# Rounding two of eight channel tiles on POOL instead of ACT and DVE, and storing the last rows one by one

## The chip, the cores and the metric

One core of one Trainium2 chip runs the kernel. The metric is the device time of one execution in microseconds; three runs give the median. Five engines work at once, each through its own list of instructions in order: PE multiplies matrices, DVE (vector), ACT (scalar) and POOL do elementwise work, SP issues the transfers. They wait for one another on semaphores that are written out by hand in the kernel.

## The reference

The block takes four sequences of 1024 rows by 256 channels and 77 context rows for each. In short:

```python
def block(x, ctx):                                       # x (4, 1024, 256), ctx (4, 77, 256)
    a = attention(layernorm(x), ctx, ctx)                # 16 heads of 64, softmax over 77 keys,
    x = x + tanh(g_xattn) * a                            # with residual and a layernorm of its own
    h = bit_linear(layernorm(x), w1)                     # 256 -> 1024
    h = silu(depthwise_conv(h, width=3) + conv_b)
    return x + tanh(g_ffn) * bit_linear(h, w2)           # 1024 -> 256

def bit_linear(v, w):                                    # int8 rows, ternary weights
    s = 127 / clip(max(abs(v), axis=-1), 1e-5)
    return (clip(round(v * s), -128, 127) / s) @ ternary(w).T
```

The change concerns the second `bit_linear`: the 1024 hidden channels of a row are multiplied by the row's scale, rounded to whole numbers and handed as bfloat16 to the down projection.

## The kernel before

Each batch is 8 tiles of 128 rows; the hidden layer lies transposed, channels on the partitions, as 8 tiles of 128 channels by 1024 rows (`Z`, f32). The kernel is a pipeline over batches: a batch's 8 attention tiles run in 8 slots; in slots 2 to 5 of the next batch its hidden layer and convolution run, and in slots 0 and 1 of the batch after that its hidden tiles are quantised and projected down. So in the first slots of batch `b` (2 or 3) the hidden tiles of batch `b - 2` are quantised. Batch 2's hidden tiles are quantised in the drain behind the last attention slot, while the last batch's hidden layer already starts; the last batch (`B - 1`) goes in two halves of 512 rows at the very end.

Quantising a batch begins when ACT has copied the scales, spread over all partitions, into `zmax` (line 791). Of the eight tiles, six (`QUANT_DVE`, 0 to 5) are multiplied by DVE, which writes int8 and so rounds (`quantise`, line 1234), and ACT widens them to bfloat16 in `qT` (`widen`, line 799). The int8 data lie in rows of `Z` that are free, tile 0's in the place of `qT`'s tile 7. Tiles 6 and 7 (`QUANT_POOL`) are multiplied by POOL (`scaled`, line 541), and ACT rounds them in two passes: one adds the constant 12582912 (`magic`, line 802), one subtracts it and writes bfloat16 (line 804). `WIDEN` is the order of the eight on ACT. PE's `down` (line 1699) waits until all eight are done; from the third row group on it also waits for `result` (line 1241), in which DVE takes a group out of PSUM, scales it and adds it to `X`.

In these first slots POOL has other work around `scaled`: `normalised_row` (line 528) makes the next attention input, `gated` (lines 555 to 570) finishes an attention tile with its residual into `X`, which SP, DVE's `row_stats` (line 1068) and ACT need, `dequantised_rows` (line 535) prepares the hidden layer's input, `normalise` (line 549) divides the softmax terms. DVE runs `softmax_max`, the quantisations, `row_stats` and the results in a fixed order; ACT's `value_rows` (line 706) copies, which PE's next transposes need, stand behind five of the widenings. In the drain POOL runs tile 6, `gated` of row tile 6, tile 7, `gated` of row tile 7.

For the last batch DVE multiplies all eight tiles of each half (`last_quantise`, line 1193) and ACT widens them (`last_widen`, line 786). For the second half PE goes through the tiles one by one as they come (line 1839). At the end SP stores each half of the last batch in one transfer of 512 KB (`store`, line 464).

Of the kernel before, what the change touches and what calls it, by code (L numbers as in the profile page):

```python
# [5 lines left out]
def flamingo_gated_block(  # L6
# [38 lines left out]
    P = 128  # L45
# [18 lines left out]
    CONSTS = 9  # L64
# [9 lines left out]
    WIDEN = [0, 6, 1, 2, 7, 3, 4, 5]  # L74
# [9 lines left out]
    with stack:  # L84
# [48 lines left out]
        minus_magic = sb("minus_magic", [P, 1])  # L133
# [137 lines left out]
        last_maxed = sem("last_row_maxima")  # L271
        zmaxT = sem("zmax_transposed")
# [159 lines left out]
        def _(sp):  # L432
# [41 lines left out]
            for h in range(2):  # L474
                store(B - 1, h)
            for h in range(2):
                sp.wait_ge(out_stored[h], 16 * B)
# [3 lines left out]
        def _(pool):  # L481
# [4 lines left out]
            pool.memset(minus_magic[:, :], -MAGIC).then_inc(consts, 1)  # L486
# [126 lines left out]
            dequantised_rows(B - 1, 1)  # L613


        @block.scalar
        def _(act):
# [124 lines left out]
            def middle(f, j):  # L742

                if f:

                    wait(act, qT_ready, f - 1, max(WIDEN.index(k) for k in (j, min(j + 1, NF - 1))), NF)
# [17 lines left out]
            def last_middle(h, j):  # L764

                n = h * NF + j
                if h == 0:
                    wait(act, qT_ready, B - 2, max(WIDEN.index(k) for k in (j, min(j + 1, NF - 1))), NF)
# [12 lines left out]
            def last_widen(h, j):  # L781
                n = h * NF + j
# [10 lines left out]
            def widen(f, j):  # L793

                if j == WIDEN[0]:
                    wait(act, ffn_out, f - 1, NT - 1, NT)
                if j in QUANT_DVE:
                    wait(act, z_quant, f, QUANT_DVE.index(j), len(QUANT_DVE))
                    nc.scalar.activation(qT[:, j, :], z8(j), ACT.Copy).then_inc(qT_ready, 1)
                    return  # L800
                wait(act, z_scaled, f, QUANT_POOL.index(j), len(QUANT_POOL))
                nc.scalar.activation(Z[:, z_row(j), :], Z[:, z_row(j), :], ACT.Identity, bias=magic[:, :]).then_inc(z_round, 1)
                wait(act, z_round, f, QUANT_POOL.index(j), len(QUANT_POOL))
                nc.scalar.activation(qT[:, j, :], Z[:, z_row(j), :], ACT.Identity, bias=minus_magic[:, :]).then_inc(qT_ready, 1)

            def first_slot(b):
# [10 lines left out]
                if b >= 2:  # L817
                    widen(b - 2, WIDEN[0])
# [5 lines left out]
                if b >= 2:  # L824
                    widen(b - 2, WIDEN[1])
                value_block(b, 7)
                if b >= 2:
                    for n in range(2, 5):
                        widen(b - 2, WIDEN[n])
                value_rows(b, 8)  # L830
                value_rows(b, 9)
                if b >= 2:
                    widen(b - 2, WIDEN[5])
                    widen(b - 2, WIDEN[6])
                p_copy(b, 0, 0)
                if b >= 2:
                    widen(b - 2, WIDEN[7])
# [69 lines left out]
            widen(B - 2, WIDEN[0])  # L907
            widen(B - 2, WIDEN[1])
            for n in range(3):
                u_high(B - 1, n)  # L910
            widen(B - 2, WIDEN[2])
            last_middle(0, 0)
            widen(B - 2, WIDEN[3])
            widen(B - 2, WIDEN[4])
            last_middle(0, 1)
            widen(B - 2, WIDEN[5])
            last_middle(0, 2)
            widen(B - 2, WIDEN[6])
            widen(B - 2, WIDEN[7])
# [23 lines left out]
            for j in range(4, NF):  # L943
                last_widen(0, j)
            last_scale_out(1)
            for j in range(NF):
# [4 lines left out]
        def _(dve):  # L951
# [470 lines left out]
            for j in range(NF):  # L1422
# [5 lines left out]
                if j >= 5:  # L1428
                    for n in range(3 * (j - 5), min(3 * (j - 4), NF)):
# [6 lines left out]
            for j in range(NF):  # L1436
# [6 lines left out]
        def _(pe):  # L1443
# [242 lines left out]
            def down(f, t):  # L1686

                if f == B - 1:
                    wait(pe, z_scale_sb, f, 0, 1)
                    wait(pe, qT_ready, f, NF - 1, NF)  # L1690
                elif f == B - 2 or t < 2:
                    wait(pe, z_scale_sb, f, 0, 1)
                    wait(pe, qT_ready, f, NF - 1, NF)
# [142 lines left out]
            for j in range(NF):  # L1836
                wait(pe, qT_ready, B - 1, NF + j, NF)
# [30 lines left out]
```

## Time and profile before

| | us |
|---|---|
| median of 3 runs | 616.37 (614.82 to 617.16) |
| the profiled execution | 617.83 |
| its span, first to last instruction | 616.0 |
| mean granted TensorE clock | 0.956 of full |
| PE busy | 523.3 |
| DVE busy | 464.4 |
| ACT busy | 424.4 |
| POOL busy | 296.6 |

Times in the rows below are from the span's start. A busy sum tells how much an engine does in all, not which wait ends a stage; for that the timeline of each stage is read engine by engine, and the chain of waits that ended last.

### The profile page before, as it was taken

To read this page: it belongs to the slowest core of one execution; us is meant where nothing else is said; L and a number is where in the kernel's file an instruction comes from. 1 tells how busy PE (TensorE), PEld (TensorE's weight loads), DVE (VectorE), ACT (ScalarE), POOL (GpSimd) and SP (SyncE) were. 2 spreads that over 40 slices of the span, in tenths; PEclk is the share of its full clock that TensorE was granted. 3 is DMA by queue.
4 is the path that set the end of the run, shared out by engine and by line. 5 is a ranking of instruction groups with operands and counts; after the bars stand their busy time and mean duration, and the time that the engine had idled before them with its cause. 6 is when DMAs were issued, how large, how long until landed. Compare 5 with 4: busy or idle time off the path is not lost.

```text
span 616.0 us, 9276 instructions
## 1 busy us (share of the span) xinstructions
PE 523.3 (85%) x2783; PEld 435.9 (71%) x2783; DVE 464.4 (75%) x1031; ACT 424.4 (69%) x1514; POOL 296.6 (48%) x336
## 2 busy tenths in 40 slices
PE   3968998699989998897999987998999886678965
PEld 2756877478868877685888866876888765556753
DVE  0263746555557999998678999986789999748886
ACT  1245674467788877778978877789698767575553
POOL 2042477853557545549365555485545463740000
PEclk9978998899999999999999999998999999869979
DMA  7700000100010000000210010001200000002002
GB/s 260 239 1 1 2 1 2 35 1 1 1 35 2 0 19 17 2 2 0 69 36 1 1 36 1 1 0 36 70 1 1 2 0 1 0 1 70 1 0 69
DMA packets 13098, 15.62 MB, mean 25 GB/s; under 512 B 1442, under 2 KB 12025, under 8 KB 13049
## 3 DMA queue, kind: packets, MB, share of 16 engines
q1 hardware_dynamic: 13049, 15.03, 7.2%
q8 instruction: 23, 0.38, 0.2%
q14 instruction: 26, 0.21, 0.1%
HBM read 10.83 MB, written 4.19 MB: 24 GB/s over the span
## 4 chain that ended last, share of the span: by engine, by line
DVE 41%; PE 36%; ACT 15%; issue 6%; DMA 1%; SPq 0%; DVEq 0%; ACTq 0%
PE pS L1594 7%; ACT E L715 6%; PE pS L1581 6%; DVE Z L1199 5%; DVE Z L1150 4%; DVE smax L1091 4%; DVE Z L1157 4%; DVE Z L1215 4%; PE pH L1699 3%; DVE tanh_buf L1215 3%; PE pS L1535 3%; PE pT L1547 2%; PE pH L1622 2%; PE pT L1565 2%; PE pS L1641 2%
## 5 line engine op out<-in xcount | busy, mean ns | idle before, releaser
L715 ACT ACTIVATE E<-pS,smax 128x77 f32<-128x77 f32 x512 | 161.0, 355 | 22.7 <-DVE smax L1091 21.2
L549 POOL TENSOR_TENSOR E<-E,srec 128x462 f32<-128x462 f32 (+1 forms) x96 | 85.1, 898 | 165.4 <-DVE srec L1096 165.4
L1594 PE MATMUL pS<-vo_sb,pT_sb 128*128 128x256 f32 x640 | 155.0, 383 | 2.1 <-ACT pT_sb L672 2.1
L1594 PEld LDWEIGHTS pS<-vo_sb,pT_sb 128*128 128x128 f32 x640 | 117.5, 191 | 19.2 <-ACT pT_sb L672 4.8
L715 ACT ACTIVATION_READ_ACCUMULATOR E<-pS,smax 128x1 f32 x512 | 120.6, 236 | 0.0
L1581 PE MATMUL pS<-qk_hi,xT_hi 128*128 128x462 f32 (+1 forms) x192 | 76.2, 400 | 5.6 <-DVE xT_lo L1042 5.1
L672 ACT ACTIVATE pT_sb<-pT 128x512 f32<-128x512 f32 (+1 forms) x96 | 52.5, 547 | 29.9 <-PE pT L1565 29.8
L1581 PE MATMUL pS<-qk_lo,xT_hi 128*128 128x462 f32 (+1 forms) x192 | 67.7, 356 | 0.0
L1091 DVE TENSOR_REDUCE smax<-pS 128x6 f32<-128x462 f32 (+1 forms) x96 | 54.8, 573 | 16.6 <-PE pS L1581 16.4
L1565 PE MATMUL pT<-ident,E 128*128 128x128 f32 x320 | 53.1, 281 | 16.7 <-ACT vo_sb L706 5.8
L1565 PEld LDWEIGHTS pT<-ident,E 128*128 128x128 f32 x320 | 40.3, 144 | 31.2 <-ACT pT_sb L672 9.4
L1581 PE MATMUL pS<-qk_hi,xT_lo 128*128 128x462 f32 (+1 forms) x192 | 52.9, 357 | 0.0
L1622 PE MATMUL pH<-uT_hi,w1T 128*128 128x512 f32 x96 | 43.3, 451 | 9.0 <-DVE Z L1157 8.1
L528 POOL TENSOR_SCALAR xn<-x_rows,mv,rstd 128x256 f32<-128x256 f32 x32 | 49.7, 1553 | 1.0 <-DVE y L1103 0.9
L753 ACT ACTIVATE Z<-pH,vecs,cw 128x512 f32<-128x512 f32 x48 | 37.3, 790 | 16.7 <-PE pH L1622 16.1
L1581 PEld LDWEIGHTS pS<-qk_hi,xT_hi 128*128 128x128 f32 x192 | 37.4, 195 | 10.3 <-DVE xT_lo L1042 7.0
L1547 PE MATMUL pT<-wo_sb,v_blk 128*128 128x256 f32 x136 | 35.7, 403 | 5.8 <-DVE xT_lo L1042 3.0
L1581 PEld LDWEIGHTS pS<-qk_lo,xT_hi 128*128 128x128 f32 x192 | 37.4, 195 | 2.4
L1622 PE MATMUL pH<-uT_lo,w1T 128*128 128x512 f32 x96 | 37.8, 394 | 0.0
L1581 PEld LDWEIGHTS pS<-qk_hi,xT_lo 128*128 128x128 f32 x192 | 35.5, 193 | 3.2
L1547 PEld LDWEIGHTS pT<-wo_sb,v_blk 128*128 128x128 f32 x136 | 25.5, 198 | 14.5 <-DVE vo_sb L1058 5.6
L1157 DVE SCALAR_TENSOR_TENSOR Z<-pH,cw,Z 128x512 f32<-128x512 f32 (+1 forms) x48 | 34.4, 729 | 0.0
(191 smaller groups left out, 1127.5 us busy)
## 6 DMA issues: line engine op xcount, KB each, us to landing
x_rows<-in_x SPq DMA_DIRECT2D x8, 512.0 KB, 3.5
out<-X SPq DMA_DIRECT2D x8, 512.0 KB, 2.9
Z<-in_L_xattn_Wk SPq DMA_DIRECT2D x1, 1024.0 KB, 7.3
Z<-in_L_xattn_Wv SPq DMA_DIRECT2D x1, 1024.0 KB, 8.0
Z<-in_L_xattn_Wq SPq DMA_DIRECT2D x1, 1024.0 KB, 9.2
wo_sb<-in_L_xattn_Wo SPq DMA_DIRECT2D x1, 1024.0 KB, 6.7
Z<-in_L_ffn_w SPq DMA_DIRECT2D x1, 1024.0 KB, 7.5
X<-in_L_ffn_w SPq DMA_DIRECT2D x1, 1024.0 KB, 9.7
```

The lines of the kernel that those rows point to most:

```text
L528: pool.tensor_scalar(xn[:, t % NX, 1:1 + D], x_rows[:, t, :], mv[:, 0, t, 0:1], rstd[:, 0, t:t + 1], ALU.subtract, ALU.mult).then_inc(xn_r ...
L549: pool.tensor_tensor(e, e, r, ALU.mult).then_inc(probs_ready, 1)
L672: nc.scalar.activation(pT_sb[:, k0:k0 + nk, :].rearrange("p k r -> p (k r)"), t_bank(("p", b, t, c))[:, 0:nk * P], ACT.Copy).then_inc(p_co ...
L715: last = nc.scalar.activation(E[:, t % 2, h * NK:(h + 1) * NK], pS[:, g, at:at + NK], ACT.Exp, bias=smax[:, t % 2, h:h + 1], accum_out=ssu ...
L1091: nc.vector.tensor_reduce(smax[:, t % 2, heads(g)], pS[:, g, 0:w].rearrange("p (h k) -> p h k", k=NK), AX, ALU.max, negate=True).then_inc( ...
L1157: nc.vector.scalar_tensor_tensor(Z[:, z_row(j), a:e], pH[:, a + 1:e + 1], cw[:, j, 2:3], Z[:, z_row(j), a:e], ALU.mult, ALU.add).then_inc( ...
L1215: nc.vector.tensor_reduce((tanh_buf if half else zmax)[:, c], Z[:, rows, c].rearrange("p j s -> p s j"), AX, ALU.max, apply_absolute_value ...
L1547: last = nc.tensor.matmul(t_bank(use)[:, 0:D], v_blk[:, j % NV, at:at + P], wo_sb[:, j, :], start=(j == js[0]), stop=(j == js[-1]))
L1565: last = nc.tensor.transpose(tile_of(t_bank(use), k, P), tile_of(E[:, t % 2, :], k0 + k, P), ident[:, :])
L1581: last = nc.tensor.matmul(pS[:, g, 0:w], rows, keys_[:, m, c0:c0 + w], start=(n == 0), stop=(n == 5))
L1594: last = nc.tensor.matmul(pO[:, 0:D], pT_sb[:, k0 + k, :], vo_sb[:, k0 + k, :], start=(k0 + k == 0), stop=(k0 + k == NKT - 1))
L1622: last = nc.tensor.matmul(pH[:, h * BANK:(h + 1) * BANK], w1T[:, m, j * P:(j + 1) * P], part[:, m, h * HALF:(h + 1) * HALF], start=(m == 0 ...
```

## The change

For tiles 6 and 7 ACT's two passes go. POOL does them itself after its multiplication, in one instruction with two constants that adds 12582912, subtracts it and writes bfloat16 into `qT`; for tile 7 it waits until ACT has widened tile 0, whose int8 data lie there. ACT's widenings are now only tiles 0 to 5 in order. In the last batch, where DVE multiplied and ACT widened all eight tiles, POOL takes tiles 6 and 7 of both halves in the same way (`last_scaled`, new): DVE quantises 2, 2 and 2 tiles in the first half where it did 3, 3 and 2, and six instead of eight in the second; PE takes the second half's tiles in the order 0, 1, 2, 6, 3, 4, 7, 5. The last four row tiles are stored one at a time, each when its result is done. A constant and its memset go.

```diff
 def scaled(f, j):
     wait(pool, z_scale_sb, f, 0, 1)
     pool.tensor_tensor(Z[:, z_row(j), :], Z[:, z_row(j), :], zmax[:, :], ALU.mult).then_inc(z_scaled, 1)
+    wait(pool, z_scaled, f, j - 6, 2)
+    if j == QUANT_POOL[0]:
+        wait(pool, ffn_out, f - 1, NT - 1, NT)
+    else:
+        wait(pool, qT_ready, f, 0, len(QUANT_DVE))
+    pool.tensor_scalar(qT[:, j, :], Z[:, z_row(j), :], MAGIC, -MAGIC, ALU.add, ALU.add).then_inc(z_round, 1)
+
+def last_scaled(h, j):
+    n = 2 * h + j - 6
+    wait(pool, z_scale_sb, B - 1, h, 1)
+    pool.tensor_tensor(Z[:, z_row(j), half(h)], Z[:, z_row(j), half(h)], zmax[:, half(h)], ALU.mult)\
+        .then_inc(last_scaled_s, 1)
+    pool.wait_ge(last_scaled_s, n + 1)
+    if n == 0:
+        wait(pool, ffn_out, B - 2, NT - 1, NT)
+    pool.tensor_scalar(qT[:, j, half(h)], Z[:, z_row(j), half(h)], MAGIC, -MAGIC, ALU.add, ALU.add)\
+        .then_inc(last_rounded, 1)
...
 def widen(f, j):
-    wait(act, z_scaled, f, QUANT_POOL.index(j), len(QUANT_POOL))
-    nc.scalar.activation(Z[:, z_row(j), :], Z[:, z_row(j), :], ACT.Identity, bias=magic[:, :]).then_inc(z_round, 1)
-    wait(act, z_round, f, QUANT_POOL.index(j), len(QUANT_POOL))
-    nc.scalar.activation(qT[:, j, :], Z[:, z_row(j), :], ACT.Identity, bias=minus_magic[:, :]).then_inc(qT_ready, 1)
+    wait(act, z_quant, f, j, len(QUANT_DVE))
+    nc.scalar.activation(qT[:, j, :], z8(j), ACT.Copy).then_inc(qT_ready, 1)
...
-    for n in range(3 * (j - 5), min(3 * (j - 4), NF)):
+    for n in range(2 * (j - 5), 2 * (j - 4)):
         last_quantise(0, n)
...
-for h in range(2):
-    store(B - 1, h)
+store(B - 1, 0)
+for t in range(NT // 2, NT):
+    wait(sp, res_done, B - 1, t, NT)
+    sp.dma_start(out_v[B - 1, :, t, :], X[:, (B - 1) % 2, t, :]).then_inc(out_stored[1], 16)
```

## Rows read from the trace of the kernel before

**Rows 1.** The page: busy time by engine, and the chain that ended last

```profile
PE 523.3 (85%) x2783; PEld 435.9 (71%) x2783; DVE 464.4 (75%) x1031; ACT 424.4 (69%) x1514; POOL 296.6 (48%) x336
...
DVE 41%; PE 36%; ACT 15%; issue 6%; DMA 1%; SPq 0%; DVEq 0%; ACTq 0%
```

**Rows 2.** Groups by line and shape: xcount, busy us, mean ns, idle before

```profile
L528 POOL TENSOR_SCALAR xn<-x_rows,mv,rstd 128x256 f32<-128x256 f32 x32 | 49.7, 1553 | 1.0 <-DVE y L1103 0.9
L559 POOL TENSOR_SCALAR y<-y,y_rstd 128x256 f32<-128x256 f32 x32 | 31.7, 989 | 3.4
L535 POOL TENSOR_SCALAR u<-u,aback 128x256 f32<-128x256 f32 x32 | 15.1, 487 | 26.0 <-ACT u L731 26.0
L487 POOL MEMSET k_blk<- 128x1232 f32 x1 | 1.1, 1127 | 0.0
...
L804 ACT ACTIVATE qT<-Z,minus_magic 128x1024 bf16<-128x1024 f32 x6 | 6.9, 1149 | 0.2
L802 ACT ACTIVATE Z<-Z,magic 128x1024 f32<-128x1024 f32 x6 | 6.9, 1143 | 0.7 <-POOL Z L541 0.7
```

**Rows 3.** Timeline of POOL, batch 2's first slots: start, length (us), instruction, xcount

```profile
276.94 6.69 POOL L541 TENSOR_TENSOR Z<-Z 128x1024 f32<-128x1024 f32 x2 [2.49 <-ACT Z L791]
283.62 1.86 POOL L535 TENSOR_SCALAR u<-u,aback 128x256 f32<-128x256 f32 x4
285.44 3.50 POOL L549 TENSOR_TENSOR E<-E,srec 128x462 f32<-128x462 f32 x3
...
291.77 1.52 POOL L559 TENSOR_SCALAR y<-y,y_rstd 128x256 f32<-128x256 f32 x1
...
294.59 0.73 POOL L570 TENSOR_TENSOR X<-x_rows,y 128x256 f32<-128x256 f32 x1
```

**Rows 4.** Timeline of DVE, same stretch: quantisations, row statistics, first result

```profile
278.44 2.98 DVE L1234 TENSOR_TENSOR Z<-Z 128x1024 int8<-128x1024 f32 x1
...
285.15 1.40 DVE L1234 TENSOR_TENSOR Z<-Z 128x1024 int8<-128x1024 f32 x1
...
290.03 3.88 DVE L1234 TENSOR_TENSOR Z<-Z 128x1024 int8<-128x1024 f32 x3
...
295.81 0.42 DVE L1068 BATCH_NORM_STATS2 stats<-X 128x6 f32<-128x256 f32 x1
...
299.35 0.48 DVE L1241 SCALAR_TENSOR_TENSOR X<-pH,deq,X 128x256 f32<-128x256 f32 x1 [2.05 <-PE pH L1699]
```

**Rows 5.** Timelines of ACT and PE, same stretch: tile 0 widened; PE's wait

```profile
278.94 1.09 ACT L799 ACTIVATE qT<-qT 128x1024 bf16<-128x1024 int8 x1
...
293.28 0.66 PE L1565 MATMUL pT<-ident,E 128*128 128x128 f32 x4 [2.89 <-ACT vo_sb L706]
```

**Rows 6.** Timelines of DVE and POOL in the drain

```profile
530.02 3.26 DVE L1234 TENSOR_TENSOR Z<-Z 128x1024 int8<-128x1024 f32 x1
...
536.23 0.79 POOL L570 TENSOR_TENSOR X<-x_rows,y 128x256 f32<-128x256 f32 x1
...
538.03 0.41 DVE L1068 BATCH_NORM_STATS2 stats<-X 128x6 f32<-128x256 f32 x1
...
538.37 1.59 DVE L1145 TENSOR_TENSOR last_lo<-pS,last_hi 128x512 fp32r<-128x512 f32 x3
```

**Rows 7.** Timeline, last batch's first half: the scale row, a triple of quantisations

```profile
584.66 0.60 ACT L779 ACTIVATE Z<-pH 128x512 f32<-128x512 f32 x1 [2.44 <-PE pH L1665]
...
587.41 1.89 DVE L1193 TENSOR_TENSOR z_last<-Z 128x512 int8<-128x512 f32 x3
```

**Rows 8.** Timeline of the tail: quantisations, widenings, the last store

```profile
605.01 4.90 DVE L1193 TENSOR_TENSOR z_last<-Z 128x512 int8<-128x512 f32 x8 [0.65 <-ACT Z L779]
605.74 4.84 ACT L786 ACTIVATE qT<-z_last 128x512 bf16<-128x512 int8 x8 [0.76 <-DVE z_last L1193]
...
612.65 0.37 SPq L464 DMA_DIRECT2D out<-X  x1
```

**Rows 9.** Transfers from 590 to 620 us: rate in 40 equal slices

```profile
GB/s 0 0 0 0 0 0 0 0 0 0 0 0 0 0 0 0 0 22 0 0 195 350 154 0 0 0 0 0 0 0 0 195 350 154 0 0 0 0 0 0
```

More of the change, by code:

```diff
@@ L271, in flamingo_gated_block @@
         last_maxed = sem("last_row_maxima")
+        last_scaled_s = sem("last_rows_scaled")
+        last_rounded = sem("last_rows_rounded")
         zmaxT = sem("zmax_transposed")
@@ L371, in vo_done, with rows_free, quantised @@
                 wait(eng, vo_dve, b, i, NKT - len(VO_ACT))
+        def rows_free(eng, f, j):
+            if j in QUANT_POOL:
+                wait(eng, z_round, f, j - QUANT_POOL[0], len(QUANT_POOL))
+            else:
+                wait(eng, qT_ready, f, min(j + 1, len(QUANT_DVE) - 1), len(QUANT_DVE))
+        def quantised(eng, f):
+            wait(eng, qT_ready, f, len(QUANT_DVE) - 1, len(QUANT_DVE))
+            wait(eng, z_round, f, len(QUANT_POOL) - 1, len(QUANT_POOL))
         def silu_done(eng, f, j):
@@ L613, in _ @@
             dequantised_rows(B - 1, 1)
+            for h in range(2):
+                for j in QUANT_POOL:
+                    last_scaled(h, j)
         @block.scalar
@@ L744, in middle @@
                 if f:
-                    wait(act, qT_ready, f - 1, max(WIDEN.index(k) for k in (j, min(j + 1, NF - 1))), NF)
+                    rows_free(act, f - 1, j)
                 if j == NF - 1 and f < B - 1:
@@ L767, in last_middle @@
                 if h == 0:
-                    wait(act, qT_ready, B - 2, max(WIDEN.index(k) for k in (j, min(j + 1, NF - 1))), NF)
+                    rows_free(act, B - 2, j)
                 wait(act, hid_done, B - 1, n, 2 * NF)
@@ L824, in first_slot @@
                 if b >= 2:
-                    widen(b - 2, WIDEN[1])
+                    widen(b - 2, 1)
                 value_block(b, 7)
                 if b >= 2:
-                    for n in range(2, 5):
-                        widen(b - 2, WIDEN[n])
+                    widen(b - 2, 2)
                 value_rows(b, 8)
@@ L942, in _ @@
             last_silu(1, NF - 1)
-            for j in range(4, NF):
+            for j in (4, 5):
                 last_widen(0, j)
             last_scale_out(1)
-            for j in range(NF):
+            for j in QUANT_DVE:
                 last_widen(1, j)
@@ L1435, in _ @@
                 result(B - 1, t)
-            for j in range(NF):
+            for j in QUANT_DVE:
                 last_quantise(1, j)
@@ L1835, in _ @@
             last_scale_broadcast(1)
-            for j in range(NF):
-                wait(pe, qT_ready, B - 1, NF + j, NF)
+            for n, j in enumerate((0, 1, 2, 6, 3, 4, 7, 5)):
+                if j in QUANT_POOL:
+                    pe.wait_ge(last_rounded, len(QUANT_POOL) + j - 5)
+                else:
+                    wait(pe, qT_ready, B - 1, len(QUANT_DVE) + j, len(QUANT_DVE))
                 for t in range(NT // 2, NT):
                     last = nc.tensor.matmul(down_bank(B - 1, t)[:, 0:D], qT[:, j, t * P:(t + 1) * P],
-                                            w2T[:, j, :], start=(j == 0), stop=(j == NF - 1))
-                    if j == NF - 1:
+                                            w2T[:, j, :], start=(n == 0), stop=(n == NF - 1))
+                    if n == NF - 1:
                         last.then_inc(ffn_out, 1)
```

45 lines of the change are left out of this document (19 added, 26 removed).

## Prediction

> **What bounds the kernel now.** I read the page first: DVE carries 41% of the chain that ended last, PE 36%, ACT 15%; POOL is on none of it, and is busy 48% of the span [rows 1]. The reader should see that ACT, which the change relieves, carries little of the chain, and POOL, which it loads, none yet. An average hides stages, so I then read the timeline engine by engine in the four places the change touches: the first two slots of batches 2 and 3 (one pattern, 127 us apart), the drain after the last attention row, the first half of the last rows, and the tail.
>
> In the first slots (batch 2) POOL works without a gap from the arrival of the scale row: two multiplications, four dequantised rows, three normalisations, one normalised row and the gated row 7 of the batch before, which ends at 295.32 [rows 3]. DVE wants that row at 295.81 for its statistics, ahead of the softmax maximum and the results [rows 4]; so POOL has 0.49 us of slack. After that DVE idles 2.05 us for PE until the first result at 299.35 [rows 4]. PE in turn idled 2.89 us until 293.28 for a copy by ACT, which stood behind ACT's four rounding passes [rows 5]. These three numbers are the core of the forecast: what ACT could give back (at most 2.89 us), and how late POOL may be (0.49 + 2.05 = 2.54 us) before the results, and with them the down projection's third row group, come later than now.
>
> **Part 1, what ACT loses.** Per batch it drops two passes for each of two tiles: 2 x (1143 + 1149) ns = 4.6 us [rows 2], three times. In the first slots PE's wait of 2.89 us is the only thing on the path that this shortens.
>
> **Part 2, what POOL gains: the unknown price T.** Twice per batch POOL adds a one-input pass over 1024 columns with two constants, writing bfloat16. No row shows this form. Nearest is the dequantisation, two arithmetic steps on 256 columns, first operand a constant: 487 ns [rows 2]. Four times that is 1.9 us. If only the columns grow, at a memset's pace (1127 ns for 1232 columns, 0.9 ns each, [rows 2]), it is 0.49 + 768 x 0.9 ns = 1.2 us. But two other one-input forms on 256 columns take 989 and 1553 ns [rows 2]; four times the dearest is 6.2 us. I exclude a negative price, as work is added to one queue. I take 1.5 us, the middle of the two readings of the nearest row, and keep 1.2 to 6.2 for the range.
>
> POOL's queue behind the new passes: in the first slots the dequantised rows, the normalisations that PE's next transposes want, and the gated row. The wait on tile 0's widening, new for the second tile, costs nothing: that widening ends at 280.03 [rows 5], before POOL's first multiplication is over. Twice 1.5 us makes the gated row 3.0 us later, 2.54 of which are slack: +0.45. A collision comes on top. DVE's quantisations read two tiles of SBUF, and so do POOL's multiplications, and they exclude each other: one quantisation took 2.98 us and another 3.26, against 3.88 for three (1.29 each), each time beside one multiplication [rows 4, 6]; the difference, 2.0 us, is the multiplication itself, and the 3.35 us it shows [rows 3] include a quantisation ahead of it. Moved later by the passes, POOL meets the third quantisation (285.15) and the last three (from 290.03) with other instructions than now: between 0 and one quantisation, 1.2 us, more. I take half: +1.0 per batch, +2.0 for two (from 2 x -0.1 at T = 1.2 to 2 x +9.9 at 6.2).
>
> A one-input pass holds DVE up for less than its own length: one of 1.52 us stood among those three quantisations, and they still took 1.29 each, its own end coming later instead (its mean is 989 ns, so it waited some 0.5 us) [rows 2 to 4]. The Trainium skill, page "SBUF — State Buffer", section "SBUF: two separate sides", says that a GpSimd instruction reading SBUF and a DVE instruction with two SBUF inputs exclude each other for the whole instruction; the two-input rows agree (3.26 us), the one-input row shows less. By the page's rule each pass would cost DVE its full T, some 0.4 us more in the tail than I count.
>
> **Part 3, the drain.** POOL rounds tile 6 ahead of the gated row 6, and that row ended at 537.02; DVE's statistics of it end just before 538.37, where the low parts of the transposed rows start, and PE's last hidden layer waits for these [rows 6]. So there is 1.0 us of slack against T = 1.5, and the third quantisation is held up by the pass besides, up to 1.0: +0.5 to +1.5, I take +1.0. The second pass delays the gated row 7 by 3.0 in all; DVE reads that one two steps later, and by then runs late itself, so I don't count it twice (without any slack it would be 2.0 more). ACT's 4.6 us are off the path here, since DVE's statistics come first.
>
> **Part 4, first half of the last rows.** DVE quantises 2, 2 and 2 tiles where it did 3, 3 and 2; two of the triples lie on the path (1.89 us each at 587.41 and again 3.25 later), so -2 x 0.63 = -1.26 [rows 7]. POOL starts at 585.26 [rows 7] with multiply, round, multiply, round over 512 columns: 1.1 and 0.8 us each (half of 2.0 plus some start, half of 1.5). It is done near 589.1, so DVE's first pair, due at 587.41, meets the last two: 1.1 to 1.7 us lost. Net -0.2 to +0.5; I take 0.
>
> **Part 5, the tail.** Eight quantisations run without a gap, 4.90 us from 605.01, and ACT and PE follow a step behind [rows 8]. Six take 3.68, saving 1.22. But POOL's two multiplications start at the same scale row and exclude them: 2 x 1.05; the passes hold DVE for part of their length: 2 x 0.65. DVE ends at 605.01 + 3.68 + 2.1 + 1.3 = 612.1 instead of 609.9: +2.2. If only the multiplications exclude, +0.9; if nothing does, -1.2. PE's new order (6 and 7 put between the others) lets POOL's tiles come late, but not DVE's. The last store goes in four of 128 KB. From issue to the end of the span is now 3.35 us, 2.9 of it to landing, for 512 KB [rows 8]. DVE's results come 0.43 us apart and one issue takes 0.37, so the issues keep up, and only the last quarter's transfer is exposed. At the 350 GB/s of the fullest slice [rows 9] 512 KB take 1.5 us and a quarter 0.4, so up to 1.1 us goes; with no gain as the other end I take -1.0, since nothing else is on the queues. Tail: +1.2. One memset less at the start is 0.1 us beside the loads: 0.
>
> **Sum.** +2.0 + 1.0 + 0 + 1.2 = +4.2 us. The profiled execution took 617.83 us (span 616.0), 1.5 above the median of 616.37; it would become 622.0, the median 620.5.
>
> **Rival 1, rounding at the memset's pace.** With T = 1.2 POOL's gated row comes 2.4 later, inside the slack of 2.54, and PE gets part of its 2.89 us back: -0.5 per batch; drain +0.5, first half 0, tail +0.9. Sum +0.4: 616.8, no change. For it: the dequantisation's 487 ns already hold a start cost that four times the columns need not pay four times. Against it: its two neighbours cost two and three times as much. The Trainium skill, page "GPSIMD Engine Reference", section "4.1 Engine selection", has one-input operations on GpSimd at roughly line rate, which would be this rival; the 989 and 1553 ns rows do not show that.
>
> **Rival 2, POOL hides everything and ACT's relief counts.** If passes and quantisations interleave without loss and the gated row stays in its slack, PE regains its wait, say 1.9 of 2.89 in two batches (-3.8), the first half gains its 1.26, the tail 1.2 and 1.0: -7.3, 609. For it: POOL is at 48%, and ACT's copy is what PE waited for. Against it: the 2.98 and 3.26 us rows, and the slack of 0.49.
>
> **Rival 3, the passes cost what the dearest one-input row costs.** T near 4 to 6 us puts POOL 8 to 12 us behind in each batch: from T = 1.3 on each further microsecond costs two per batch. At T = 4: 2 x 5.5 + 3.5 + 1 + 4 = +19.5, 636.
>
> **How the numbers follow.** Forecast 0.42 (618.5 to 625 by its own bounds), rival 1 0.28, rival 2 0.22, rival 3 0.08. About 0.5% (3.1 us) is what a measurement of this kernel can tell from no change. Faster by more than that: rival 2 and a little of rival 1, 0.24. Within: most of rival 1 and the lower end of the forecast, 0.34. Slower: 0.42. The range must reach rival 2 and the forecast's upper bounds; it leaves out rival 3 and the far side of rival 2: 609 to 628.
>
> **What would show it.** A pass over 1024 columns at 1.5 us and over 512 at 0.8. In batches 2 and 3 the gated row some 3 to 4 us later against the first multiplication, DVE waiting for it ahead of the statistics, PE's transposes starting earlier than before but the third down projection later. In the drain the low parts of the transposed rows about 1 us later. In the tail, quantisations that take over 1.2 us beside POOL's multiplications, and a last landing near 2 us. The forecast is wrong if passes are under 1.2 us or over 2, if the quantisations of the tail stay at 0.62 us pitch, or if DVE doesn't wait for the gated row.

## The result and the profile after

The changed kernel took 634.88 us (median of 4 runs, 633.35 to 635.99) against 616.76 us for the kernel before on the same chip: ratio 1.030, 95% interval 1.0278 to 1.0322, 18 us slower. The forecast was 620.5. The result is outside the range on record (609 to 628) and close to rival 3 (636), which had a chance of 0.08.

The page of the kernel after, busy time by engine and the chain that ended last:

```profile
PE 528.7 (84%) x2783; PEld 439.2 (69%) x2783; DVE 467.9 (74%) x1027; ACT 410.9 (65%) x1498; POOL 333.7 (53%) x349
...
DVE 39%; PE 34%; ACT 10%; POOL 8%; issue 6%; DMA 1%; POOLq 0%; SPq 0%; DVEq 0%; ACTq 0%
```

Against [rows 1] ACT's busy sum fell by 13.5 us and POOL's rose by 37.1. POOL, on none of the chain before, now carries 8% of it.

Where the 17.0 us of span went, from the starts of the same instructions in both traces (POOL's first multiplication of batch 2, of batch 3 and of the drain; ACT's copy of the scale row of either half; DVE's last pair of results):

| stage | before | after | difference |
|---|---|---|---|
| start to batch 2's multiplication | 276.94 | 275.09 | -1.85 |
| batch 2's to batch 3's | 127.27 | 133.98 | +6.71 |
| batch 3's to the drain's | 124.60 | 129.55 | +4.95 |
| drain's to the first half's scale row | 55.85 | 62.23 | +6.38 |
| to the second half's scale row | 19.72 | 18.50 | -1.22 |
| to the last pair of results | 7.37 | 10.27 | +2.90 |
| to the end | 4.25 | 3.38 | -0.87 |

The first line holds nothing that the change touches but a memset. In the kernels below that leave POOL's queue ahead of it alone it lies between 273.7 and 276.5. Other stages vary too where nothing in them is changed: batch 3's from 123.2 to 124.7, the drain's from 54.9 to 56.9, scale row to scale row from 19.1 to 19.8 (batch 2's only from 127.2 to 127.3). So single stages are compared, with these spreads in mind, and whole times only with their intervals.

POOL's groups by shape (count, busy us, mean ns of one):

```profile
L559 POOL TENSOR_SCALAR qT<-Z 128x1024 bf16<-128x1024 f32 x6 | 26.9, 4492 | 0.6
...
L547 POOL TENSOR_SCALAR u<-u,aback 128x256 f32<-128x256 f32 x32 | 20.3, 650 | 25.5 <-ACT u L764 25.5
L553 POOL TENSOR_TENSOR Z<-Z 128x1024 f32<-128x1024 f32 x6 | 17.3, 2876 | 6.7 <-ACT Z L824 6.7
...
L570 POOL TENSOR_SCALAR qT<-Z 128x512 bf16<-128x512 f32 x4 | 8.4, 2088 | 0.4
```

The new pass takes 4.49 us over 1024 columns and 2.09 over 512; the prediction had 1.5 and 0.8. What it does in batch 2's first slots, in the timelines of POOL, PE and DVE:

```profile
275.09 3.39 POOL L553 TENSOR_TENSOR Z<-Z 128x1024 f32<-128x1024 f32 x1 [2.50 <-ACT Z L824]
278.57 4.50 POOL L559 TENSOR_SCALAR qT<-Z 128x1024 bf16<-128x1024 f32 x1
283.04 2.37 POOL L553 TENSOR_TENSOR Z<-Z 128x1024 f32<-128x1024 f32 x1
285.50 4.48 POOL L559 TENSOR_SCALAR qT<-Z 128x1024 bf16<-128x1024 f32 x1
289.97 4.49 POOL L547 TENSOR_SCALAR u<-u,aback 128x256 f32<-128x256 f32 x4
294.43 2.53 POOL L579 TENSOR_TENSOR E<-E,srec 128x462 f32<-128x462 f32 x3
...
300.65 0.74 POOL L600 TENSOR_TENSOR X<-x_rows,y 128x256 f32<-128x256 f32 x1
...
276.58 2.98 DVE L1258 TENSOR_TENSOR Z<-Z 128x1024 int8<-128x1024 f32 x1
...
296.45 1.09 PE L1589 MATMUL pT<-ident,E 128*128 128x128 f32 x4 [6.55 <-POOL E L579]
297.18 0.73 PE L1605 MATMUL pS<-qk_hi,xT_hi 128*128 128x462 f32 x1
297.72 0.59 PE L1605 MATMUL pS<-qk_lo,xT_hi 128*128 128x462 f32 x1
...
301.43 0.42 DVE L1092 BATCH_NORM_STATS2 stats<-X 128x6 f32<-128x256 f32 x1 [0.91 <-issue]
...
303.15 3.66 PE L1724 MATMUL pH<-w2T,qT 128*128 128x256 bf16 x32
...
304.23 0.48 DVE L1265 SCALAR_TENSOR_TENSOR X<-pH,deq,X 128x256 f32<-128x256 f32 x1 [1.31 <-PE pH L1724]
```

Counted from POOL's first multiplication, as in [rows 3]: the gated row ends at 26.30 us instead of 18.38, 7.92 later, and DVE waits 0.91 us for it (the profile names no releaser, but the row ends at 301.39 and DVE starts at 301.43). But that row doesn't end the stage, since DVE then waits 1.31 us more for PE. The longer wait is PE's: 6.55 us for the softmax terms that POOL normalises after its passes, where it had waited 2.89 us for ACT [rows 5]. Its transposes start 21.36 us after the multiplication instead of 16.34: +5.02. Then PE runs slowly; the windows view shows the granted clock (the number in front of the DMA share):

```profile
284.30:286.00 1.70, 1.68 (x8) 1.15 (x7) 1.70 (x1) 1.25 (x3) 1.61 (x2) 1.00 0.00 0
...
296.40:300.20 3.80, 3.75 (x13) 3.35 (x14) 0.32 (x1) 2.63 (x10) 3.61 (x5) 0.50 0.00 0
```

For 3.8 us behind the long wait the granted clock is 0.50, the 1.2 GHz level, and a product takes 0.59 us where it took 0.37; before, it stood at 1.00 there. From the transposes to the down projection (303.15) 6.70 us pass instead of 5.00: +1.70. The two make +6.72, the stage's difference.

Batch 3 has the same wait of 6.55 us, and its transposes are as late (21.37 us after the multiplication instead of 16.34). But there the kernel before had lost clock as well: its mean granted clock from the transposes to the down projection was 0.74, and this took 6.58 us, behind a wait of 2.90 us like the one that left the clock at 1.00 in batch 2. The changed kernel takes 6.29 us there. So the clock adds nothing in batch 3, and the stage is 4.95 us longer and not 6.7.

The drain, timelines of POOL, DVE and PE:

```profile
542.10 4.50 POOL L559 TENSOR_SCALAR qT<-Z 128x1024 bf16<-128x1024 f32 x1
...
553.27 4.49 POOL L559 TENSOR_SCALAR qT<-Z 128x1024 bf16<-128x1024 f32 x1
...
550.91 0.42 DVE L1092 BATCH_NORM_STATS2 stats<-X 128x6 f32<-128x256 f32 x1 [3.12 <-issue]
...
551.25 1.60 DVE L1169 TENSOR_TENSOR last_lo<-pS,last_hi 128x512 fp32r<-128x512 f32 x3
...
561.88 0.42 DVE L1092 BATCH_NORM_STATS2 stats<-X 128x6 f32<-128x256 f32 x1 [2.46 <-issue]
...
552.91 0.37 PE L1665 MATMUL pS<-last_hi,w1T 128*128 128x2 f32 x1 [8.49 <-DVE last_lo L1169]
...
564.42 0.37 PE L1665 MATMUL pS<-last_hi,w1T 128*128 128x2 f32 x1 [3.15 <-DVE Z L1194]
```

The low parts start 12.63 us after the multiplication, against 9.56 by [rows 6] (538.37 - 528.81): +3.07. The second wait, for gated row 7, is on the path as well: PE's fourth group of hidden products (564.42) starts 11.51 us after its first ones instead of 9.27, +2.24. The last +1.25 comes between the down projection's second half and the scale row, in stretches where the granted clock is 0.92 and 0.98 instead of 1.00; drains in which nothing is changed differ by more than that. (The three make 6.56; 0.2 is won back between them.)

The tail, timelines of POOL, DVE, PE and the store queue:

```profile
620.03 1.77 POOL L565 TENSOR_TENSOR Z<-Z 128x512 f32<-128x512 f32 x1 [11.90 <-ACT Z L812]
621.88 2.24 POOL L570 TENSOR_SCALAR qT<-Z 128x512 bf16<-128x512 f32 x1
624.10 1.59 POOL L565 TENSOR_TENSOR Z<-Z 128x512 f32<-128x512 f32 x1
625.77 2.24 POOL L570 TENSOR_SCALAR qT<-Z 128x512 bf16<-128x512 f32 x1
...
619.98 6.25 DVE L1217 TENSOR_TENSOR z_last<-Z 128x512 int8<-128x512 f32 x6 [0.65 <-ACT Z L812]
...
628.07 0.39 PE L1867 MATMUL pT<-w2T,qT 128*128 128x256 bf16 x2 [0.74 <-POOL qT L570]
...
629.34 1.81 SPq L488 DMA_DIRECT2D out<-X  x4
```

DVE is done with its six at 626.23 (1.04 us each, 0.61 before [rows 8]). POOL's chain of four ends last, at 628.01, and PE waits 0.74 us for it. Counted from the scale row, ACT's last widened tile comes 1.35 us later than before (7.55 instead of 6.20), and POOL's last pass 1.11 us behind that. From the last pair of results to the end it is 0.87 us less.

### The profile page after: what moved, and what is told of

Read it like the earlier page. It is cut to its first block, busy times and chain, and to the rows that moved or that the text cites. A ratio compares the mean times of both kernels' runs of the same rounds, so it can differ in the third digit from the quotient of the medians.

```text
span 633.0 us, 9281 instructions
## 1 busy us (share of the span) xinstructions
PE 528.7 (84%) x2783; PEld 439.2 (69%) x2783; DVE 467.9 (74%) x1027; ACT 410.9 (65%) x1498; POOL 333.7 (53%) x349
## 3 DMA queue, kind: packets, MB, share of 16 engines
HBM read 10.83 MB, written 4.19 MB: 24 GB/s over the span
## 4 chain that ended last, share of the span: by engine, by line
DVE 39%; PE 34%; ACT 10%; POOL 8%; issue 6%; DMA 1%; POOLq 0%; SPq 0%; DVEq 0%; ACTq 0%
PE pS L1618 7%; PE pS L1605 5%; ACT E L748 5%; DVE Z L1223 5%; DVE smax L1115 4%; DVE Z L1174 4%; DVE Z L1181 4%; DVE Z L1239 4%; PE pH L1724 3%; DVE tanh_buf L1239 3%; PE pS L1559 3%; POOL qT L559 2%; PE pS L1665 2%; PE pH L1646 2%; PE pT L1589 2%
## 5 line engine op out<-in xcount | busy, mean ns | idle before, releaser
L579 POOL TENSOR_TENSOR E<-E,srec 128x462 f32<-128x462 f32 (+1 forms) x96 | 83.2, 878 | 161.9 <-DVE srec L1120 161.9
L1115 DVE TENSOR_REDUCE smax<-pS 128x6 f32<-128x462 f32 (+1 forms) x96 | 54.9, 574 | 24.7 <-PE pS L1605 24.5
L1605 PEld LDWEIGHTS pS<-qk_hi,xT_hi 128*128 128x128 f32 x192 | 37.1, 193 | 10.2 <-DVE xT_lo L1066 7.0
L1665 PE MATMUL pS<-last_hi,w1T 128*128 128x2 f32 (+1 forms) x64 | 25.5, 407 | 15.5 <-DVE last_lo L1169 8.5
```

The costliest lines, as they stand in the source:

```text
L579: pool.tensor_tensor(e, e, r, ALU.mult).then_inc(probs_ready, 1)
L1115: nc.vector.tensor_reduce(smax[:, t % 2, heads(g)], pS[:, g, 0:w].rearrange("p (h k) -> p h k", k=NK), AX, ALU.max, negate=True).then_inc( ...
L1605: last = nc.tensor.matmul(pS[:, g, 0:w], rows, keys_[:, m, c0:c0 + w], start=(n == 0), stop=(n == 5))
L1665: last = nc.tensor.matmul(pairs[n % 2][:, cols], w1T[:, m, j * P:(j + 1) * P], part[:, m, cols], start=(m == 0 and part is last_hi), stop= ...
```

## Experiments

**Where the time sits: body and end apart.** Three kernels carry parts of the change. The first has POOL's rounding in batches 0 to 2 alone, with the last batch's quantisation and stores as before:

Against the changed kernel:

```diff
-for h in range(2):
-    for j in QUANT_POOL:
-        last_scaled(h, j)
...
-                    for n in range(2 * (j - 5), 2 * (j - 4)):
+                    for n in range(3 * (j - 5), min(3 * (j - 4), NF)):
                         last_quantise(0, n)
...
-            for j in QUANT_DVE:
+            for j in range(NF):
                 last_quantise(1, j)
```

> The change in batches 0 to 2 alone; the last batch's two halves and the last store are as in the kernel before. Theory 'price' (the pass costs 4.5 us where 1.5 was counted, and POOL's queue carries it to the end): the first slots of batches 2 and 3 and the drain hold nearly all of the 18 us: +6.7, +5.0 and +6.4 between the stages' marks in the two traces, so 633 to 635 here. Rival 'ends' (a good part of the loss is DVE and POOL excluding each other in the last batch): 622 to 628.

Measured: 632.10 us against 616.58, ratio 1.0261 (1.0237 to 1.0285). Its stages are +6.85, +5.00 and +6.39 up to the first half's scale row, those of the whole change within 0.2, and its tail is 7.37 as before. So 15.5 of the 18.1 us lie in the first slots and the drain.

The second has the four single stores alone; against the kernel before:

```diff
-for h in range(2):
-    store(B - 1, h)
+store(B - 1, 0)
+for t in range(NT // 2, NT):
+    wait(sp, res_done, B - 1, t, NT)
+    sp.dma_start(out_v[B - 1, :, t, :], X[:, (B - 1) % 2, t, :]).then_inc(out_stored[1], 16)
```

> The kernel before with only the last four rows stored one by one. From issue of the last transfer to the end of the span was 3.35 us for 512 KB and is 2.2 in the changed kernel. Theory 'exposed transfer': -1.1 us, 615.6. Rival 'fixed cost' (the landing's time doesn't depend on size, or four issues in a row add up): within 0.3 us of the kernel before.

Measured: 616.54 us against 616.58, ratio 0.9989 (0.9975 to 1.0003). In the trace the last results stand 3.35 us ahead of the end instead of 4.25: -0.90, a size that the interval of the total neither shows nor excludes.

The third adds the first half of the last rows:

```diff
+for j in QUANT_POOL:
+    last_scaled(0, j)
...
-                    for n in range(3 * (j - 5), min(3 * (j - 4), NF)):
+                    for n in range(2 * (j - 5), 2 * (j - 4)):
                         last_quantise(0, n)
```

> The kernel before with POOL taking tiles 6 and 7 of the last batch's first half alone (DVE quantises 2, 2 and 2 instead of 3, 3 and 2), and the last rows stored one by one. In the changed kernel the stretch from the first half's scales to the second half's was 1.22 us shorter than before, though POOL's passes took 1.9 us each there. Theory 'POOL idle' (POOL has nothing queued behind it in this stretch, so its slow passes cost nothing and DVE's two quantisations on the path go): -1.2 and -1.1, 614.4. Rival 'exclusion' (the quantisations that are left wait for POOL's multiplications as much as is saved): -1.1 alone.

Measured: 614.01 us against 616.58, ratio 0.9961 (0.9947 to 0.9976). Scale row to scale row is 18.52 us; the kernel with the stores alone has 19.07 there and the profile before 19.72, so 0.55 to 1.2 us are gained.

**What sets the price of the pass.** POOL runs the candidate forms one after another at the start, each waiting for the one before, on 128 partitions of f32 data:

```diff
+step(pool.tensor_scalar(low, src, MAGIC, -MAGIC, ALU.add, ALU.add))
...
+step(pool.tensor_scalar(src[:, 0:256], src[:, 0:256], -MAGIC, one, ALU.add, ALU.mult))
...
+step(pool.tensor_scalar(low, src, MAGIC, 1.0, ALU.add, ALU.mult))
...
+step(pool.tensor_scalar(low, src, MAGIC, None, ALU.add))
...
+step(pool.tensor_copy(eight, src))
+step(pool.tensor_scalar(low, src, one, one, ALU.add, ALU.add))
```

> The kernel before, with one-engine work of POOL put ahead of its first wait, each step waiting for the last: the pass of the change (two constants, add and add) over 1024, 512 and 256 columns and with f32 output, then other forms on the same columns. The time of this kernel means nothing, only the lengths of the steps. Theory 'form' (add and add is a slow form of the two-step operation): the pass takes about 4.5 us over 1024 columns here too, with f32 output as with bfloat16, while add and multiply over 1024 columns takes 1.2 to 1.9 us (487 ns on 256 columns in the kernel before). Theory 'output' (writing bfloat16 is what is slow): the pass with f32 output takes under 2 us, and add and multiply with bfloat16 output about 4.5. Theory 'port' (the pass is slow only beside DVE's quantisations): everything here is under 2 us, as DVE does little at this point.

Measured, timeline of POOL (L515, L520, L523, L525, L528 and L529 are the six lines of the diff in order):

```profile
5.28 3.65 POOL L515 TENSOR_SCALAR qT<-u 128x1024 bf16<-128x1024 f32 x1
9.02 3.63 POOL L516 TENSOR_SCALAR u<-u 128x1024 f32<-128x1024 f32 x1
...
16.44 1.92 POOL L518 TENSOR_SCALAR qT<-u 128x512 bf16<-128x512 f32 x1
...
19.62 0.48 POOL L520 TENSOR_SCALAR u<-u,y 128x256 f32<-128x256 f32 x1
...
22.63 1.05 POOL L523 TENSOR_SCALAR qT<-u 128x1024 bf16<-128x1024 f32 x1
...
26.72 2.78 POOL L525 TENSOR_SCALAR qT<-u 128x1024 bf16<-128x1024 f32 x1
...
33.10 1.04 POOL L528 CAST qT<-u 128x1024 int8<-128x1024 f32 x1
34.25 5.70 POOL L529 TENSOR_SCALAR qT<-u,y 128x1024 bf16<-128x1024 f32 x1
```

Two added constants take 3.65 us, the same when f32 is written (3.63), so bfloat16 is not the price. An addition followed by a multiplication takes 1.05, less than a third, and even less than the addition alone (2.78). The dequantisation, add then multiply, is of the cheap kind: 0.48 us per 256 columns here, 487 ns in [rows 2]. The price hangs on the operations; why two additions are dear was not tried. In the kernel the pass shows 4.50: DVE's quantisation begun at 276.58 lasts 2.98 us, so it ends 0.99 us after the pass begins at 278.57, and 4.50 is 0.85 above 3.65.

**Only the price changed: one cheap pass, then two.** Both keep the queues of the run with the body alone.

```diff
-pool.tensor_scalar(qT[:, j, :], Z[:, z_row(j), :], MAGIC, -MAGIC, ALU.add, ALU.add).then_inc(z_round, 1)
+pool.tensor_scalar(qT[:, j, :], Z[:, z_row(j), :], MAGIC, 1.0, ALU.add, ALU.mult).then_inc(z_round, 1)
```

> The change in batches 0 to 2 alone, with POOL's pass in a form that the probe found fast: add and multiply by 1, bfloat16 output, 1.05 us for 1024 columns instead of 3.65. It leaves out the subtraction of the constant, so two tiles hold wrong values; only the time is read. Theory 'price' (POOL's queue as the prediction had it, 2 x T less a slack of 2.54 us per batch, T less 1.0 in the drain): -0.3 to -0.5 in each batch, +0.1 to +0.5 in the drain, so 615.5 to 617. Rival 'order' (what costs is not the pass but that ACT and POOL now do these tiles in another order, and POOL's multiplications still exclude DVE's quantisations): 625 or more, with PE's transposes again late by 5 us.

Measured: 615.72 us against 616.28, ratio 0.9987 (0.9973 to 1.0001). The passes take 1.89 us (behind a quantisation) and 1.04; the stages of batches 2 and 3 are -0.5 and -1.9, the drain's +1.2 (57.09, hardly above drains that are left alone). Of batch 3's -1.9 some 1.4 are clock and not this edit: the granted clock stays at 1.00 from the transposes to the down projection, where the kernel before had 0.74. It also stays at 1.00 there in the run with the end alone, further down, whose batch 3 is as before and takes 123.16 us.

```diff
-pool.tensor_scalar(qT[:, j, :], Z[:, z_row(j), :], MAGIC, -MAGIC, ALU.add, ALU.add).then_inc(z_round, 1)
+pool.tensor_scalar(Z[:, z_row(j), :], Z[:, z_row(j), :], MAGIC, 1.0, ALU.add, ALU.mult).then_inc(z_first, 1)
+wait(pool, z_first, f, j - 6, 2)
+pool.tensor_scalar(qT[:, j, :], Z[:, z_row(j), :], -MAGIC, 1.0, ALU.add, ALU.mult).then_inc(z_round, 1)
```

> The same place, with two fast passes in a row (add the constant and multiply by 1 in f32; subtract it and multiply by 1, writing bfloat16), so T is about 2.3 us with the wait between. Theory 'price': 2 x 2.3 - 2.54 = +2.1 in each batch, up to 0.6 more for a collision, +1.3 to 1.8 in the drain: 622 to 624. Rival 'threshold' (nothing is lost as long as POOL's normalisations are done before PE's transposes are ready for them): within 2 us of the kernel before. Rival 'order': 630, as with the slow pass.

Measured: 626.18 us against 616.28, ratio 1.0161 (1.0141 to 1.018). Timelines of POOL and PE in batch 2:

```profile
278.26 1.89 POOL L558 TENSOR_SCALAR Z<-Z 128x1024 f32<-128x1024 f32 x1
280.24 1.04 POOL L560 TENSOR_SCALAR qT<-Z 128x1024 bf16<-128x1024 f32 x1
...
293.72 1.08 PE L1587 MATMUL pT<-ident,E 128*128 128x128 f32 x4 [5.63 <-POOL E L580]
```

A tile's rounding takes 3.0 us with the gap, PE still waits for POOL, and the stages are +3.84, +3.15 and +4.19 (60.04 for the drain's). With 4.5 us per tile they were +6.71, +4.95 and +6.38. With the queues alike and the price at 1.0 to 1.9, 3.0 and 4.5 us the total goes from no loss, over 9.9 us, to 15.5: the price of the pass carries the body's loss. The total is 2 to 4 us above what I expected with 2.3 us per tile; with 3.0 the prediction's formula gives 8.9.

**Order of the drain.** On POOL the gated rows go ahead of the tiles they had waited for:

```diff
-scaled(B - 2, QUANT_POOL[0])
 gated(B - 1, NT - 2)
-scaled(B - 2, QUANT_POOL[1])
+scaled(B - 2, QUANT_POOL[0])
 gated(B - 1, NT - 1)
 row_rstd(1, B - 1, 1)
+scaled(B - 2, QUANT_POOL[1])
```

> The change in batches 0 to 2 alone with its slow pass, but in the drain POOL finishes row tile 6 before it multiplies and rounds channel tile 6, and row tile 7 and its scale before channel tile 7. Theory 'queue' (in the drain the pass costs only because the gated rows stand behind it): the drain, from POOL's first work on the scale row to the last batch's first scales, falls from 62.2 us back to 56 to 57, the whole to 626 to 627. Rival 'moved wait' (PE's down projection then waits for the later channel tiles instead): the drain stays over 60.

Measured: 632.61 us against 616.28, ratio 1.0258 (1.0234 to 1.0282), as without the reordering. From ACT's copy of the drain's scale row to the first half's it takes 61.62 us instead of 63.34 (56.95 in the kernel before the change), for PE's down projection now waits for tile 7 (timeline of PE, then of POOL):

```profile
566.13 2.08 PE L1718 MATMUL pH<-w2T,qT 128*128 128x256 bf16 x9 [3.03 <-POOL qT L557]
...
562.33 3.65 POOL L557 TENSOR_SCALAR qT<-Z 128x1024 bf16<-128x1024 f32 x1
```

The wait moved. This pass, beside no quantisation, takes the probe's 3.65 us.

**The end alone.** The kernel before with both halves of the last rows and the stores of the change:

```diff
+for h in range(2):
+    for j in QUANT_POOL:
+        last_scaled(h, j)
...
-            for j in range(NF):
+            for j in QUANT_DVE:
                 last_quantise(1, j)
```

> The kernel before with the end of the change alone: both halves of the last rows (POOL multiplies and rounds tiles 6 and 7 of each) and the four single stores; batches 0 to 2 as before. Theory (price of the pass with two added constants, which ends last on POOL's own queue): scale row of the second half to the last results +2.9 us (10.27 against 7.37), first half -0.5, last stores -0.9: +1.5, about 617.8. Rival (the end as the prediction sized it, DVE bound and held up by exclusion): tail +2.2, first half 0, stores -1.0: +1.2, hardly to be told apart in the total, but in the tail DVE, not POOL, would be the last to finish. Rival that the body's lateness made the tail worse: here the tail is shorter than 10.27 by 0.5 us or more.

Measured: 617.04 us against 616.04, ratio 1.0020 (1.0001 to 1.004). The tail is 10.28 us, so its +2.9 does not come from the body's delay. Body and end together, +15.5 and +1.0, make 16.5 of the +18.1 of the whole change; each of the two has an interval that reaches over 1 us to either side.

The same with two cheap passes per half tile:

```diff
-pool.tensor_scalar(qT[:, j, half(h)], Z[:, z_row(j), half(h)], MAGIC, -MAGIC, ALU.add, ALU.add)
+pool.tensor_scalar(Z[:, z_row(j), half(h)], Z[:, z_row(j), half(h)], MAGIC, 1.0, ALU.add, ALU.mult)
...
+pool.tensor_scalar(qT[:, j, half(h)], Z[:, z_row(j), half(h)], -MAGIC, 1.0, ALU.add, ALU.mult)
```

> As the run of the end alone, but in both halves each rounding on POOL is two instructions of the cheap form (add the constant, times 1.0; then subtract it, times 1.0, bfloat16), 0.5 us per 256 and 1.1 us per 1024 columns in the probe, so about 0.7 each over 512. Theory (price): POOL's chain in the tail is 2 x (2.24 - 1.4) = 1.7 us shorter at most, so scale row to last results 8.6 to 9.2 instead of 10.27, total about 1.2 to 1.7 under the run of the end alone. Rival (exclusion: every pass waits for a quantisation of DVE, 0.6 us each, however short it is): four passes instead of two per half wait, the tail stays within 0.4 us of 10.27.

Measured: 617.58 us against 616.04, ratio 1.0028 (1.001 to 1.0046), no gain over the run before. Timelines of DVE and POOL in its tail:

```profile
603.44 7.08 DVE L1216 TENSOR_TENSOR z_last<-Z 128x512 int8<-128x512 f32 x6 [0.64 <-ACT Z L802]
...
605.34 0.94 POOL L557 TENSOR_SCALAR Z<-Z 128x512 f32<-128x512 f32 x1
606.36 0.93 POOL L560 TENSOR_SCALAR qT<-Z 128x512 bf16<-128x512 f32 x1
```

The tail is 9.79 us, 0.49 less and not the 1.1 to 1.7 expected: two passes take 1.95 us with their gap instead of 2.24, and DVE's six quantisations take 7.08 instead of 6.25. In the tail the price is not all; four short passes cost DVE 0.83 us more than two long ones. Why was not tried.

**A version that beats both.** POOL multiplies and then copies to int8, a form of the cheap kind (1.04 us), and ACT widens in one pass instead of two; the first half and the stores are those of the change, the second half is that of before.

```diff
+pool.tensor_copy(pool8(j), Z[:, z_row(j), :]).then_inc(z_round, 1)
...
-nc.scalar.activation(Z[:, z_row(j), :], Z[:, z_row(j), :], ACT.Identity, bias=magic[:, :]).then_inc(z_round, 1)
 wait(act, z_round, f, QUANT_POOL.index(j), len(QUANT_POOL))
-nc.scalar.activation(qT[:, j, :], Z[:, z_row(j), :], ACT.Identity, bias=minus_magic[:, :]).then_inc(qT_ready, 1)
...
+nc.scalar.activation(qT[:, j, :], pool8(j), ACT.Copy).then_inc(qT_ready, 1)
```

> Another way to the change's aim, on top of the first half and the stores: POOL multiplies and then copies to int8, which the probe has at 1.04 us for 1024 columns, and ACT widens these two tiles in one pass like the other six, instead of two passes. Theory 'price': POOL gets 2 x 1.1 us later per batch, inside its slack of 2.54, and ACT's copies that PE waits for come 2 x 1.25 us earlier: -0.5 to -1.5 per batch beside the 2.6 us that first half and stores gave: 611 to 613. Rival 'DVE's results bind' (PE's earlier start only waits at the results): 614, as without it.

Measured: 612.24 us against 616.28, ratio 0.9935 (0.9913 to 0.9957). The stages of batches 2 and 3 are 126.73 and 122.67 us, -0.5 and -1.9, the latter again with the clock at 1.00; the drain takes 57.16. PE's wait of 2.89 us for ACT is gone from its timeline there. The first half and the stores alone stood at 0.9961 (0.9947 to 0.9976), and the two intervals overlap a little: the -0.5 in each batch speaks for a gain from the int8 copies themselves, but the totals don't show it. In the drain DVE waits 1.42 us for the gated row, which the next two runs tried to win back. The first takes the order tried above:

```diff
 dequantised_rows(B - 1, 0)
-scaled(B - 2, QUANT_POOL[0])
 gated(B - 1, NT - 2)
-scaled(B - 2, QUANT_POOL[1])
+scaled(B - 2, QUANT_POOL[0])
 gated(B - 1, NT - 1)
 row_rstd(1, B - 1, 1)
+scaled(B - 2, QUANT_POOL[1])
```

> The version in which POOL multiplies and then copies to int8 and ACT widens in one pass (612.2 us), with POOL's drain in another order: gated row 6, tile 6, gated row 7, tile 7 instead of tile 6 first. In that version's drain DVE waited 1.42 us for the gated row. Theory (the gated row leads the drain): the drain 0.7 to 1.4 us shorter, 610.8 to 611.5. Rival (the wait only moves to the down projection of batch 2, which needs tiles 6 and 7, as in the same reordering of the change's body, where the drain gained 1.7 but the total did not fall): within 0.5 us of 612.2.

Measured: 618.02 us against 616.04, ratio 1.0038 (1.0019 to 1.0057): worse by about 6 us than without the reordering, as neither theory had it. Timelines of POOL, ACT and PE:

```profile
542.96 0.88 POOL L522 TENSOR_TENSOR rstd<-var_eps,minus_half 128x3 f32<-128x3 f32 x1 [5.82 <-DVE var_eps L1112]
...
547.56 1.06 ACT L832 ACTIVATE qT<-qT 128x1024 bf16<-128x1024 int8 x1 [7.40 <-POOL qT L553]
...
550.90 0.37 PE L1669 MATMUL pS<-last_hi,w1T 128*128 128x2 f32 x1 [7.14 <-DVE Z L1198]
```

DVE no longer waits for the gated row, but tile 7 stands behind POOL's row deviations, which wait 5.82 us for DVE; ACT waits for tile 7, and the copies behind it hold DVE and PE. The next run puts tile 7 ahead of the deviations:

```diff
 gated(B - 1, NT - 1)
+scaled(B - 2, QUANT_POOL[1])
 row_rstd(1, B - 1, 1)
-scaled(B - 2, QUANT_POOL[1])
```

> As the run with the gated row first, but tile 7 goes ahead of POOL's row deviations instead of behind them: gated row 6, tile 6, gated row 7, tile 7, then the deviations. In the run before this one POOL's deviations waited 5.82 us for statistics of DVE, tile 7 stood behind them, ACT waited 7.40 us for it and PE 7.14 us for what stood behind it on ACT; but PE's last hidden layer had started 1.8 us earlier (133.5 us after batch 3's first multiplication against 135.3). Theory (head of line on POOL): tile 7 is there by about 541 against ACT's 540.2, so PE's 7 us wait goes and most of the 1.8 us stays: 610.5 to 611.7. Rival (the tiles are needed early by ACT's own order, and any later place for them costs): 613 or more, with a wait of ACT for POOL over 2 us still in the drain.

Measured: 612.45 us against 615.65, ratio 0.9942 (0.992 to 0.9964). ACT's wait falls from 7.40 to 0.24 us and the 6 us come back, so tile 7's place behind the deviations was the cause. Against the first int8 version nothing is gained: the expected 610.5 to 611.7 was missed, and the 1.2 us by which PE's last hidden layer starts earlier are not told from no change in the total.

## Why the prediction was wrong

**The step that failed is the price T in part 2.** I took 1.5 us, from the dequantisation, as the row nearest in number of operations. That row is an addition followed by a multiplication; the pass is two additions. The probe shows 1.05 to 1.12 us for the first pair and 3.65 for the second, and the kernel 4.50. The two dearer rows I named, 989 and 1553 ns per 256 columns, pointed the right way, and the upper bound of 6.2 held the value, but I gave that side a chance of 0.08. The Trainium skill, page "GPSIMD Engine Reference", section "4.1 Engine selection", has one-input operations at roughly line rate: 1.04 us for 1024 columns of a copy is near what rival 1 made of it (1.2), and 3.65 for two additions is not. Rival 3 had the size right; its working for 4 us gave +19.5, and 18.1 came. That the total is so near is luck, since its parts are off both ways: 11, 3.5, 1 and 4 us for batches 2 and 3, the drain, the first half and the end, where the traces have 11.7, 6.4, -1.2 and 2.0.

**Part 2, the slots: size near, path wrong.** The formula 2T less 2.54 (without the 0.6 us for a collision) gives 6.46 at T = 4.5 and 3.46 at 3.0; the traces have +6.71 and +4.95, then +3.84 and +3.15. But the 2.54 us of slack were those of DVE's statistics and first result. With one cheap pass this account holds: the gated row ends 2.19 us later, DVE waits 1.91 us for it, and the first result comes 0.38 us earlier. At 4.5 us what ended last was PE's wait for the softmax terms, a step of POOL's queue that I named and did not price. The terms come 9.87 us later (from 12.00 to 21.87 us after the multiplication), of which PE had some 4.85 to spare. The passes make 9.0 of this; the dequantised rows, now beside three of DVE's quantisations, take 4.49 us instead of 1.86, and the multiplications and normalisations win 1.9 back. The clock at 0.50 after the wait added 1.70 in batch 2, and nothing in batch 3. That the numbers meet is partly chance. "PE's transposes starting earlier" was wrong for the changed kernel: +5.02. DVE did wait for the gated row, as said.

**Part 1, ACT's relief,** came to nothing while POOL was late. With a quick POOL, in two kernels of different make (one cheap pass; the int8 copy), the transposes start 2.5 us earlier, and 0.5 us per batch of this reaches the end of the stage. What batch 3 gains beyond that is clock.

**Part 3, the drain,** +1.0 foreseen, +6.38 measured. The first gated row: +3.07, close to T less 1.0 = 3.5. Leaving out the second pass was wrong: I gave its price as 2.0 and didn't count it, as DVE would "run late itself". DVE waits 2.46 us there, and PE comes 2.24 later. The 1.25 behind it I had not foreseen; drains that are left alone differ by as much.

**Part 4, the first half,** 0 foreseen, 0.55 to 1.2 us gained, beyond the -0.2 of its bounds: POOL's steps there (1.3 and 1.9 us instead of 1.1 and 0.8) cost one of DVE's three pairs 0.43 us (1.71 instead of 1.28) and the other two nothing.

**Part 5, the tail,** +2.2 foreseen, +2.90 measured, by another engine. DVE took 6.25 us and not the 7.1 I had: against six alone (3.68) it lost 2.57, as much as two of POOL's multiplications (1.29 each in the first half, where they run beside no quantisation, and not the 1.05 that I had from a reading of 2.0 for 1024 columns; the probe's single one took 2.36), and nothing for the passes. POOL's own four steps ended last. The stores gave 0.87 to 0.90 where 1.0 was taken.

**The exclusion.** By the Trainium skill, page "SBUF — State Buffer", section "SBUF: two separate sides", a pass of POOL that reads SBUF would keep DVE's quantisations out for its whole length. The tail agrees for the multiplications, as the 2.57 us show. The passes wait for a running quantisation (0.85 us in the slots, 0.3 in the tail: 2.24 against 1.92), but they do not keep DVE out for their whole length: in the tail they cost DVE nothing that shows. The first half shows it best, timelines of POOL and DVE:

```profile
602.91 1.95 POOL L570 TENSOR_SCALAR qT<-Z 128x512 bf16<-128x512 f32 x1
...
606.20 1.92 POOL L570 TENSOR_SCALAR qT<-Z 128x512 bf16<-128x512 f32 x1
...
603.60 1.28 DVE L1217 TENSOR_TENSOR z_last<-Z 128x512 int8<-128x512 f32 x2
...
606.25 1.71 DVE L1217 TENSOR_TENSOR z_last<-Z 128x512 int8<-128x512 f32 x2
```

The pair that began 0.69 us into a pass ran beside it without loss, and the pair that began 0.05 us into one lost 0.43. So the measurement decides against the whole length. (By the prediction's own 0.8 and 0.65 us the whole length would have added 0.3 us to its tail, not 0.4.)

## What to carry to other kernels

Price an instruction by a row with the same operations on the same kinds of operands; the same opcode, input count and width say little. Where no such row is there and the neighbours differ threefold, measure the form by itself first, and until then give the dear end a real chance. When a queue is made longer, follow every consumer behind the new work to its own wait, not only the one with the least slack, and count the clock that a waiting TensorE can lose.

## What was not expected of the hardware

- On POOL the operations and the kind of their operands set the price of a two-step instruction: per 1024 columns 1.05 us for add and multiply, 3.65 for two additions of constants, 5.70 for two additions of per-partition values. One addition alone takes 2.78, so a multiplication by 1.0 added to it makes it 1.7 us cheaper.
- A copy from f32 to int8 takes POOL 1.04 us for 1024 columns, as much as one to bfloat16.
- After PE's 6.55 us of waiting in batch 2 the granted clock stood at 0.50 for 3.8 us, and the next products took 0.59 us instead of 0.37. In the kernel before, two waits of 2.9 us ended differently: behind batch 2's the clock stayed at 1.00, behind batch 3's it averaged 0.74.
- A two-constant pass of POOL waited for a running quantisation of DVE, but a pair of quantisations that began 0.69 us into such a pass ran at its usual 1.28 us.
